# Eleven middle turns of a convolution pipeline rolled into a hardware loop, and the strip copies issued ahead of the early output pieces

## The chip, the cores and the metric

The kernel runs on one core of one Trainium2 chip. The metric is the device time of that core in microseconds. Three runs of the kernel before gave a median of 6067.41 us (6065.23 to 6071.65).

## What is computed

The input x holds 16 samples of 128 channels of 160 x 160 pixels, all float32. For each sample:

```python
x_proj = einsum('bchw,oc->bohw', x, proj_w)            # 128 -> 64 channels
att1 = _route(x_proj, ..., [dw1_w3, dw1_w5], dilation=1)     # one of 2 depthwise convolutions
att2 = _route(att1, ..., [dw2_w7, dw2_w9, dw2_w11], dilation=3)  # one of 3
out = concatenate([att1, att2], axis=1)
att = [out.mean(channels), out.max(channels)] -> 7x7 convolution -> sigmoid
gate = att[:, 0:1] + att[:, 1:2]
return out * gate + x
```

`_route` takes the mean of its input over the pixels, forms logits from it, and the largest picks the convolution for that sample.

## The kernel before

The work is written out by hand for each engine, with semaphores between the engines. A pipeline runs over the 16 samples in 18 turns, s = 0 to 17. In turn s the kernel projects sample s and computes its first convolution (conv1), computes the second convolution (conv2) of sample k = s-1, computes the gate of sample m = s-2 and finishes the second half of its output, and finishes the first half of the output of sample n = s-3. A full turn takes about 353 us.

The order inside a turn on TensorE: the projection as 30 fills, f = 0 to 29 (six blocks b of x, five fills k each: `project` L943 and the transposes of `turn_x` L952; the maps of conv2 are turned at L964 after the ninth fill); the small routing matmuls (L987, L994) and the spatial 7x7 convolution (`spatial`, L1017); conv1 (L1007, L1008) mixed with the output pieces (`finish2` L1038, `finish1` L1049); then conv2 (L1070) in 16 groups. conv2 already runs in hardware loops: `repeat(pe, 0, 6, groups)` and, in turns with early pieces, `repeat(pe, 6, 8, groups_and_pieces)`.

The first half of an output is finished in 16 pieces u. For each piece, attention data `at` is loaded from the scratch tensor `nat_d` and input data `xa` from x; VectorE multiplies by the gate (`gate1`, L1393), TensorE transposes (L1049), VectorE adds (`finish1`, L1402), and the piece is stored. Six of them, u = 0 to 5 (EARLY), are done during the last two passes of conv2: those are the early pieces. Their loads and stores are issued by SyncE (SP): `begin_early` issues `at` for u = 0, 1 and `xa` for u = 0, 1, 2; then `early_pieces` goes through u = 0 to 5, each time loading `at` u+2 (L488), storing piece u (L501), and loading `xa` u+2 (L495) once an older store has landed. On VectorE the order of this stretch is fixed:

```python
gate1(m, 0)
gate1(m, 1)
for u in range(EARLY):
    if u in (2, 3):
        reduce2(k, 1, u - 2)
    finish1(m, u)
    if u + 2 < EARLY:
        gate1(m, u + 2)
```

After it come the remaining reductions of conv2 (L1295, L1303) and `spread1` (L1283), which ends the turn of VectorE. GpSimd waits for `spread1` in `store_map1` (L674, L675), which ends its own turn; in the next turn it issues the loads of x for the blocks 3, 4 and 5 (L630).

The strips: when conv1 of sample s is stored in `nat_d` (6.55 MB: 160 x 160 pixels of 64 channels), `make_strips` (L531) copies all of it from `nat_d` to `strip_d`, DRAM to DRAM, with 18 DMAs of SP. They are read in the middle of the next turn, by `land` (L471), after `wait_alone(sp, strip_stored, SST * s)`. At the head of the next turn SP runs `store_map2` (two loads L423, twelve stores L432) and `load_maps` (L438), whose data VectorE takes in `combine` (L1328) before it sums block 5 of x (`take_x`, L1196) and finishes the statistics for the routing.

Every wait has a value that depends on s. All 18 turns are written out, so today these values, and all addresses that depend on s, are constants in the instructions.

Of the kernel before, what the change touches and what calls it, by code (L numbers as in the profile page):

```python
# [73 lines left out]
def conv_block(nc, x, proj_w, w1, b1, w2, b2, att1_w, att1_b, att2_w, att2_b, sp_w, sp_b, out):  # L74
    B = x.shape[0]
    ctx = ExitStack()
    with ctx:
# [188 lines left out]
        def wait_alone(eng, s, value):  # L266

            if isinstance(value, int) and value <= 0:
                return
            eng.wait_ge(s, value)  # L270
            eng.sem_inc(waits_met)
# [28 lines left out]

        def samples(eng, body):

            for s in range(B + 2):
                body(Turn(s))

        def neg_step(ap, count):
# [48 lines left out]
        def xf_count(m, u):  # L355

            return X2[u % 2] * m + (32 * (u // 2 + 1) if u < 4 else 80)

        def row_groups(r):

            return ((0, 48), (48, 6 if r == 0 else 5))
# [4 lines left out]
        def _(sp):  # L366
# [47 lines left out]
            def store_map2(m):  # L414

                for mm in range(2):
                    wait_alone(sp, map2_evac, 6 * m + 3 * mm + 3)
                    if mm == 0:
                        if isinstance(m, int) and m == 0:
                            sp.wait_ge(s_zeroed, 16 * NZ)  # L420
                        wait_alone(sp, map1_stored, 64 * (m + 1))
                        for k in range(2):
                            sp.dma_start(m1[64 * k:64 * k + 48, :, :],  # L423
                                         bass.AP(map1_d.tensor, m * (2 * 168 * W) + k * 168 * W, [[W, 48], [SPB * W, 4], [1, W]])
                                         ).then_inc(min_loaded, 16)
                    for cg in range(2):
                        for k in range(3):
                            n = 10 if (cg, k) == (1, 2) else 30
                            dst = bass.AP(map2_d.tensor, m * (2 * 168 * W) + (mm * 168 + 3) * W + 90 * cg + 30 * k,
                                          [[18 * W, BR], [W, 18], [1, n]])  # L430
                            src = Mt[k:NT:3, mm, 540 * cg:540 * cg + 540].rearrange("p (r j) -> p r j", j=30)[:, :, 0:n]
                            sp.dma_start(dst, src).then_inc(map2_stored, 16)  # L432

            def load_maps(m):
                wait_alone(sp, map2_stored, MP2 * (m + 1))
                wait_alone(sp, sp_mm, 2 * m)
                for k in range(2):
                    sp.dma_start(minc[64 * k:64 * k + 48, :, 3:3 + W],  # L438
                                 bass.AP(map2_d.tensor, m * (2 * 168 * W) + k * 168 * W, [[W, 48], [SPB * W, 4], [1, W]])
                                 ).then_inc(min_loaded, 16)  # L440

            def load_xf(m, u):
                for par in range(2 if u < 4 else 1):
                    n = min(ROWS2, H - 36 * u - 18 * par)
                    sp.dma_start(xf[u % 2][64 * par:64 * par + 64, 0:n * W],
                                 x[m, C2:C, 36 * u + 18 * par:36 * u + 18 * par + n, :].rearrange("c h w -> c (h w)")
                                 ).then_inc(xf_loaded[u % 2], 16)

            def store_xf(m, u):
                sp.wait_ge(f2_add, 45 * m + 9 * (u + 1))  # L450
                for par in range(2 if u < 4 else 1):
                    n = min(ROWS2, H - 36 * u - 18 * par)
                    sp.dma_start(out[m, C2:C, 36 * u + 18 * par:36 * u + 18 * par + n, :].rearrange("c h w -> c (h w)"),
                                 xf[u % 2][64 * par:64 * par + 64, 0:n * W]).then_inc(out2_stored[u % 2], 16)

            def load_gate(m):
                wait_alone(sp, gate_sum, m + 1)
                sp.dma_start(gate_d[m, 0:H, :].rearrange("(b i) w -> i b w", i=SPB),
                             sg[:, 0, :].rearrange("p (b w) -> p b w", w=W)).then_inc(gate_stored, 16)
                wait_alone(sp, gate_stored, 16 * (m + 1))  # L460
                for cg in range(2):
                    for k in range(3):
                        n = 10 if (cg, k) == (1, 2) else 30
                        src = bass.AP(gate_d.tensor, m * (168 * W) + 90 * cg + 30 * k, [[18 * W, BR], [W, 18], [1, n]])
                        dst = Gt[k:NT:3, 540 * cg:540 * cg + 540].rearrange("p (r j) -> p r j", j=30)[:, :, 0:n]
                        sp.dma_start(dst, src).then_inc(g2_loaded, 16)
# [16 lines left out]
            def load_x2(s):  # L483

                sp.dma_start(xsb[2][:, :, :], x[s, :, 2 * ROUT1 - 2:2 * ROUT1 + 30, :]).then_inc(x_loaded[2], 16)
# [17 lines left out]
            def begin_early(m):  # L503
                for u in range(2):
                    early_load_at(m, u)
                for u in range(3):
                    early_load_xa(m, u)
# [12 lines left out]
            def make_strips(s):  # L520
                wait_alone(sp, landed, LND * s)
                if isinstance(s, int) and s == 0:
                    sp.wait_ge(s_zeroed, 16 * NZ)
                for p in range(3):
                    for p0, n in row_groups(p):
                        d0 = p * BK * 54 * 1920 + p0 * 1920
                        f0 = s * (PIX * C2) + (p + 3 * p0) * W * C2
                        for do, fo, strips, run in ((54 * 1920, 15 * C2, 4, 1920), (15 * C2, 0, 1, 960), (5 * 54 * 1920, 135 * C2, 1, 1600)):
                            mid = [[54 * 1920, strips]] if strips > 1 else []
                            mid2 = [[1920, strips]] if strips > 1 else []  # L530
                            sp.dma_start(bass.AP(strip_d.tensor, d0 + do, [[1920, n]] + mid + [[1, run]]),  # L531
                                         bass.AP(nat_d.tensor, f0 + fo, [[3 * W * C2, n]] + mid2 + [[1, run]])).then_inc(strip_stored, 16)

            def load_g1(m):
                wait_alone(sp, pr_ready, 16 * m)
                sp.dma_start(G1[:, :, :, :].rearrange("p u r j -> p (u r) j"),
                             bass.AP(gate_d.tensor, m * (168 * W), [[10, PX1], [800, 32], [1, 10]])).then_inc(g1_loaded, 16)

            def turn(t):
                s, m = t.s, t.m  # L540
                if t.two:
                    store_map2(m)
                    load_maps(m)
                    load_gate(m)
                    load_xf(m, 0)
                    wait_alone(sp, g2_mm, m + 1)
                    load_xf(m, 1)
                    if not t.new and not t.conv2:
                        load_g1(m)
                    if t.conv2:  # L550
                        wait_alone(sp, strip_stored, SST * s)
                    for u in range(NU2):
                        store_xf(m, u)
                        if t.conv2:
                            land(s - 1, u)
                        if u < 3:
                            wait_alone(sp, out2_stored[u % 2], xf_count(m, u))
                            load_xf(m, u + 2)
                    if t.conv2:
                        land(s - 1, 5)  # L560
                elif t.conv2:

                    sp.wait_ge(s_ones, 1)
                    wait_alone(sp, strip_stored, SST * s)
                    for bc in range(BK):
                        land(s - 1, bc)
                if t.new:
                    store_att1(s)
                if t.two and (t.new or t.conv2):
                    load_g1(m)  # L570
                if t.new:
                    wait_alone(sp, att1_stored, ST1 * (s + 1))
                    wait_alone(sp, red1_steps, s + 1)
                    if t.early:
                        begin_early(m)
                    if t.next:
                        load_x2(s + 1)
                    if t.early:
                        early_pieces(m)
                    make_strips(s)  # L580

            samples(sp, turn)
            for q in range(2):
                sp.wait_ge(out2_stored[q], X2[q] * B)
# [931 lines left out]
```

## Time and profile before

| | |
|---|---|
| median of three runs | 6067.41 us |
| the profiled execution's own time | 6065.23 us |
| its span, first to last instruction | 6063.4 us |
| TensorE matmuls busy | 4839.7 us (80%) |
| VectorE, ScalarE, GpSimd busy | 52%, 47%, 17% |
| mean granted TensorE clock | 0.881 |
| DMA | mean 212 GB/s |

Busy time is the union of an engine's instructions; instructions that only wait, branch, compute a register or issue a DMA are not in it. In a row of a timeline the first number is the start in us from the span's start, the second the duration of the merged instructions, and the bracket at the end the engine's idle time before it and what ended it. "issue" means that nothing that the profile shows was waited for. The turn that the timelines show is s = 6; its conv2 starts at 2227.86 us, and turn 7 starts on TensorE at 2340.72 us.

### The profile page before, as it was taken

To read this page: it belongs to the slowest core of one execution; us is meant where nothing else is said; L and a number is where in the kernel's file an instruction comes from. 1 tells how busy PE (TensorE), PEld (TensorE's weight loads), DVE (VectorE), ACT (ScalarE), POOL (GpSimd) and SP (SyncE) were. 2 spreads that over 40 slices of the span, in tenths; PEclk is the share of its full clock that TensorE was granted. 3 is DMA by queue.
4 is the path that set the end of the run, shared out by engine and by line. 5 is a ranking of instruction groups with operands and counts; after the bars stand their busy time and mean duration, and the time that the engine had idled before them with its cause. 6 is when DMAs were issued, how large, how long until landed. Compare 5 with 4: busy or idle time off the path is not lost.

```text
span 6063.4 us, 156224 instructions
## 1 busy us (share of the span) xinstructions
PE 4839.7 (80%) x62816; PEld 3258.9 (54%) x62816; DVE 3152.8 (52%) x3931; ACT 2834.7 (47%) x5378; POOL 1053.2 (17%) x1574
## 2 busy tenths in 40 slices
PE   5678888888888888888888888788888889884453
PEld 2237464655747455474746546474654747464442
DVE  3315446454755645475564646556454755645345
ACT  3455454545545454544545544454545445451120
POOL 2001011111212111121211111121111112111322
PEclk9889898898989889898989989898898989897675
DMA  9655777878988787898878788887878888786957
GB/s 228 191 145 180 191 178 223 222 220 216 256 209 212 221 220 217 217 257 213 214 224 220 223 210 251 210 215 223 217 220 211 257 214 209 220 201 177 223 128 193
DMA packets 1033175, 1284.55 MB, mean 212 GB/s; under 512 B 670750, under 2 KB 865737, under 8 KB 1001886
## 3 DMA queue, kind: packets, MB, share of 16 engines
q1 hardware_dynamic: 899468, 723.43, 50.1%
q0 software_dynamic: 64304, 410.01, 21.4%
q10 hardware_dynamic: 69026, 146.11, 9.2%
q8 instruction: 234, 3.83, 0.3%
q14 instruction: 143, 1.16, 0.1%
HBM read 950.16 MB, written 456.70 MB: 232 GB/s over the span
## 4 chain that ended last, share of the span: by engine, by line
PE 52%; DMA 19%; SPq 8%; DVE 8%; issue 7%; ACT 3%; ACTq 2%; POOL 1%; DVEq 0%; POOLq 0%
PE psC L1070 19%; PE psA L1007 10%; PE psA L1008 10%; SPq L432 6%; DMA out_dram<-RX 5%; DMA RX<-in_x_dram 5%; DMA RX<-w_d 4%; PE psB L1038 4%; PE psA L943 3%; PE psB L1049 3%; PE psB L1017 2%; DVE RX L1379 2%; DMA map_d<-RX 2%; PE psB L952 1%; DVE MM L1295 1%
## 5 line engine op out<-in xcount | busy, mean ns | idle before, releaser
L1070 PE MATMUL psC<-RX 61*60 61x96 f32 (+7 forms) x49152 | 1492.2, 269 | 257.5 <-issue 112.9
L1070 PEld LDWEIGHTS psC<-RX 61*60 61x60 f32 x49152 | 1423.7, 135 | 324.4 <-issue 310.7
L860 ACT ACTIVATE L<-psC 124x120 f32 (+4 forms) x2048 | 394.8, 287 | 910.4 <-PE psC L1070 865.8
L1007 PE MATMUL psA<-X,RX 128*128 128x240 f32 x1280 | 639.9, 589 | 126.5 <-ACT RX L825 125.1
L667 POOL COPY RX<-RX 64x720 f32<-64x720 f32 x512 | 438.9, 863 | 1708.4 <-DMA RX<-w_d 1705.6
L1038 PE MATMUL psB<-ident,L 124*128 124x124 f32 x2160 | 417.7, 336 | 321.9 <-DVE RX L1379 279.0
L830 ACT ACTIVATE X<-psA,bias 128x246 f32<-128x246 f32 x1024 | 636.8, 735 | 57.2 <-issue 22.7
L1295 DVE TENSOR_REDUCE MM<-L 124x135 f32<-124x2160 f32 (+1 forms) x192 | 535.3, 2843 | 233.7 <-ACT L L860 233.7
L1008 PE MATMUL psA<-X,RX 128*128 128x240 f32 x1280 | 632.4, 583 | 0.0
L1379 DVE TENSOR_TENSOR RX<-psB,RX 128x360 f32<-128x360 f32 (+7 forms) x1200 | 366.3, 351 | 473.3 <-DMA RX<-in_x_dram 242.4
L850 ACT ACTIVATE RX<-L 128x1080 f32 (+1 forms) x256 | 543.2, 2129 | 132.3 <-DMA L<-strip_d 132.2
L943 PE MATMUL psA<-RX,projt 128*64 128x512 f32 x1600 | 466.3, 664 | 167.6 <-DMA RX<-in_x_dram 111.3
L1271 DVE TENSOR_REDUCE MM<-X 128x246 f32<-128x15744 f32 x16 | 264.8, 16553 | 590.2 <-ACT X L830 590.2
L819 ACT ACTIVATE RX<-RX 32x640 f32<-32x640 f32 x320 | 234.0, 736 | 696.8 <-PE psA L1008 557.8
L1038 PEld LDWEIGHTS psB<-ident,L 124*128 124x128 f32 x2160 | 292.7, 173 | 470.4 <-issue 444.7
L783 ACT ACTIVATE RX<-psA 128x512 f32<-128x512 f32 x480 | 287.4, 599 | 464.9 <-PE psA L943 422.2
L952 PEld LDWEIGHTS psB<-ident,RX 128*128 128x128 f32 x1920 | 210.4, 146 | 461.4 <-ACT RX L783 326.5
L1007 PEld LDWEIGHTS psA<-X,RX 128*128 128x128 f32 x1280 | 270.4, 223 | 336.2 <-issue 311.3
L1008 PEld LDWEIGHTS psA<-X,RX 128*128 128x128 f32 x1280 | 285.9, 223 | 228.8 <-issue 207.5
L1007 PE MATMUL psA<-X,MM 128*128 128x240 f32 x768 | 383.5, 588 | 15.1 <-ACT MM L825 15.1
L1008 PE MATMUL psA<-X,MM 128*128 128x240 f32 x768 | 379.6, 583 | 0.0
L952 PE MATMUL psB<-ident,RX 128*128 128x128 f32 x1920 | 329.0, 296 | 52.0 <-ACT RX L783 50.2
(122 smaller groups left out, 4802.6 us busy)
## 6 DMA issues: line engine op xcount, KB each, us to landing
RX<-in_x_dram POOLq DMA_DIRECT2D x48, 2560.0 KB, 18.6
RX<-w_d ACTq DMA_DIRECT2D x512, 180.0 KB, 4.2
RX<-in_x_dram SPq DMA_DIRECT2D x128, 720.0 KB, 10.1
out_dram<-RX SPq DMA_DIRECT2D x128, 720.0 KB, 10.3
nat_d<-X SPq DMA_DIRECT2D x320, 280.0 KB
L<-strip_d SPq DMA_DIRECT2D x192, 405.0 KB, 12.4
strip_d<-nat_d SPq DMA_DIRECT2D x48, 1440.0 KB
RX<-nat_d POOLq DMA_DIRECT2D x130, 400.0 KB, 6.5
```

Of the source, the lines that this page charges most:

```text
L667: nc.gpsimd.tensor_copy(w2t[j][64:128, :, :], w2t[j][0:64, :, :]).then_inc(w2_doubled, 1)
L830: ins = nc.scalar.activation(X[:, :, :, c:c + 1].rearrange("p b t c -> p (b t c)"), psA[pair % 2][:, ch * N1:(ch + 1) * N1], ACT.Identity, ...
L850: nc.scalar.activation(binf[q].rearrange("p (c f n) -> p c f n", c=G, f=5), Lc[:, :, bass.ds(g * G, G)].rearrange("p (n f) c -> p c f n", ...
L860: ins = nc.scalar.activation(dst[:, 0:NU2 - par, 15 * r:15 * r + nq, par, :], src[:, par:BR:2, :, :], ACT.Identity)
L943: ins = nc.tensor.matmul(o, projt[:, :], xsb[b][:, :, w0:w0 + FW], start=True, stop=True)
L952: ins = nc.tensor.transpose(psB[(b + k) % 2][:, 128 * i:128 * i + 128], xc[f % XCR][:, 128 * i:128 * i + 128], ident[:, :])
L1007: nc.tensor.matmul(o[:, :, 0:T1], w[:, ch, 96:224], rhs, start=True, stop=False, skip_group_check=True)
L1008: ins = nc.tensor.matmul(o[:, :, 1:1 + T1], w[:, ch, 224:352], rhs, start=False, stop=True, skip_group_check=True)
L1038: ins = nc.tensor.transpose(psB[t % 2][:, 124 * f:124 * f + 124], L[0:124, slot * C2:slot * C2 + 128], ident[0:124, 0:124])
L1070: ins = nc.tensor.matmul(o[:, :, 0:kk, a:b], w2t[2 * q + p][rows, ch, z:z + PB], src[rows, 2 * p + ch, 0:nf, 3 * cg + dc:3 * cg + dc + kk, ...
L1295: nc.vector.tensor_reduce(dst[0:124, mm, :].rearrange("p (f b k) -> p f b k", f=9, k=3)[:, :, par:BR:2, :], src[:, :, 0:NU2 - par, :, par, ...
L1379: return nc.vector.tensor_tensor(d, view(psB[t % 2][rows, :], 64 * g0 + c0, sdims), d, ALU.add)
```

## The change

Two edits. First, `samples`, which calls the body of each engine once per turn, writes out only the turns 0 to 3 and 15 to 17, and runs the turns 4 to 14 as a hardware loop of 11 passes with s in a register. Each engine has its own loop, and no engine waits for another one at its end. Second, in SP's turn the strip copies are issued before `early_pieces` instead of after it; `begin_early` and the load of the next sample's block 2 stay ahead of both.

```diff
         def samples(eng, body):
 
-            for s in range(B + 2):
+            for s in range(4):
+                body(Turn(s))
+            with eng.Fori(4, B - 1) as s:
+                body(Turn(s))
+            for s in range(B - 1, B + 2):
                 body(Turn(s))
...
                     if t.early:
                         begin_early(m)
                     if t.next:
                         load_x2(s + 1)
+                    make_strips(s)
                     if t.early:
                         early_pieces(m)
-                    make_strips(s)
```

The second edit holds for all turns that project a sample; early pieces exist in the turns 2 to 15.

## Rows read from the trace of the kernel before

**Rows 1.** The page, parts 1 and 3: busy time by engine; a DMA queue.

```profile
PE 4839.7 (80%) x62816; PEld 3258.9 (54%) x62816; DVE 3152.8 (52%) x3931; ACT 2834.7 (47%) x5378; POOL 1053.2 (17%) x1574
...
q8 instruction: 234, 3.83, 0.3%
```

**Rows 2.** The waits of TensorE over the span: us in total, times, longest.

```profile
PE psB L1038 <- DVE RX L1379: 279.0, 202, 12.7
...
PE psC L1070 <- issue: 112.9, 112, 4.3
PE psA L943 <- DMA RX<-in_x_dram: 111.3, 33, 9.5
```

**Rows 3.** Timeline of SP, end of turn 6 and start of turn 7.

```profile
2289.24 0.59 SPq L485 DMA_DIRECT2D X<-in_x_dram  x1
2301.79 0.31 SPq L488 DMA_DIRECT2D X<-nat_d  x1
...
2343.29 12.53 SPq L531 DMA_DIRECT2D strip_d<-nat_d  x18
...
2360.84 25.73 SPq L432 DMA_DIRECT2D map_d<-RX  x12
```

**Rows 4.** Timeline of TensorE, conv2 of turn 6 and start of turn 7.

```profile
2245.61 0.90 PE L1070 MATMUL psC<-RX 61*60 61x80 f32 x14 [3.65 <-issue]
...
2260.38 10.66 PE L1070 MATMUL psC<-RX 61*60 61x135 f32 x384 [0.38 <-POOL RX L667]
...
2326.10 0.91 PE L1049 MATMUL psB<-ident,X 80*128 80x80 f32 x10
...
2340.72 1.08 PE L943 MATMUL psA<-RX,projt 128*64 128x512 f32 x4
```

**Rows 5.** Timeline of VectorE, early pieces of turn 6 to statistics of turn 7.

```profile
2313.98 1.48 DVE L1393 TENSOR_TENSOR X<-X,G 80x1280 f32<-80x1280 f32 x1
...
2323.62 4.25 DVE L1295 TENSOR_REDUCE MM<-L 124x135 f32<-124x2160 f32 x2
...
2340.93 1.06 DVE L1402 TENSOR_TENSOR X<-psB,X 128x400 f32<-128x400 f32 x2 [0.75 <-DMA X<-in_x_dram]
...
2351.76 3.13 DVE L1283 COPY RX<-MM 28x240 f32<-28x240 f32 x8
...
2395.95 0.82 DVE L1328 TENSOR_TENSOR minc<-RX,minc 48x640 f32<-48x640 f32 x1 [9.46 <-DMA minc<-map_d]
```

**Rows 6.** DMA issues of the span: count, KB each, median us from issue to landing.

```profile
X<-in_x_dram SPq DMA_DIRECT2D x16, 2560.0 KB, 18.6
...
RX<-map_d SPq DMA_DIRECT2D x32, 120.0 KB, 19.6
minc<-map_d SPq DMA_DIRECT2D x32, 120.0 KB, 2.6
```

**Rows 7.** One stretch of the strips: us, busy by engine, PEclk, DMA share, GB/s.

```profile
2345.00:2360.00 15.00, 14.92 (x84) 6.57 (x83) 12.67 (x24) 9.32 (x17) 3.47 (x6) 1.00 0.96 312
```

**Rows 8.** Timeline of TensorE, projection and statistics of turn 7.

```profile
2373.33 1.98 PE L943 MATMUL psA<-RX,projt 128*64 128x512 f32 x4 [6.49 <-DMA RX<-in_x_dram]
...
2402.78 0.27 PE L987 MATMUL psA<-stats,projt 128*64 128x25 f32 x2 [1.30 <-DVE stats L1201]
```

**Rows 9.** Timeline of GpSimd, end of turn 6 and start of turn 7.

```profile
2355.57 0.68 POOL L674 DMA_DIRECT2D map_d<-RX  x1 [24.41 <-DVE RX L1283]
...
2357.96 1.08 POOL L630 DMA_DIRECT2D RX<-in_x_dram  x2
```

**Rows 10.** Line L278, the hardware loops' ends: count, duration in ns min/median/max.

```profile
L278 PEldq FUSED_REGOPS  x119: 50/50/50, 499.1 to 5490.8; - x119
...
L278 PEldq COMPARE_BRANCH  x119: 76/208/235, 518.0 to 5502.8; - x119
...
L278 POOLq COMPARE_BRANCH  x105: 40/45/50, 506.1 to 5496.2; - x105
```

**Rows 11.** Timeline of TensorE, turn 16, which projects nothing.

```profile
5552.61 9.55 PE L1017 MATMUL psB<-minc,wsp 112*104 112x320 f32 x28 [28.69 <-DVE minc L1331]
```

## The prediction

> **What bounds the kernel now.** I began with the page: TensorE's matmuls are busy 80% of the span, no other engine over 54% [rows 1]. So time is won or lost where TensorE idles, and in a repeating turn of about 353 us every microsecond comes back 14 times or so. Second, TensorE's waits over the span [rows 2]. The largest, the chain of output pieces in L1038, is not touched. The one for x in the projection, 111.3 us in 33 waits, is some 7 us a turn, and the strips may have a part in it. The 112.9 us under "issue" in conv2 are, as the timeline shows, met where conv2's code is run for the first time in a turn: 3.65 us before one block of it, against 0.38 us between two passes of the loop afterwards [rows 4]. I come back to that. Third, the timelines of SP, TensorE, VectorE and GpSimd over one turn's end, since both edits act there: what is SP's order, who waits for SP's loads, and who waits for those. Last, the DMA issues, for how long a transfer takes from issue to landing, alone and behind others.
>
> **What the strips do to the queue.** They are 6.55 MB. While they run almost alone the core moves 312 GB/s with the DMA engines 96% busy [rows 7], so they take 6.55 / 0.312 = 21 us at the least, and the queue is full in that time. What SP issues behind them waits: the two 120 KB loads of L423, issued 3 us behind the strips, take a median of 19.6 us to land, while 120 KB loads of the same shape later in the turn take 2.6 us [rows 6]. The twelve small stores behind them take 25.73 us to issue [rows 3], and VectorE waits 9.46 us for what they lead to [rows 5]. The Trainium skill (DMA: Bandwidth & Descriptors, "Queues, rings and completion order") has each DMA engine take the descriptors of one issuer's ring in ring order, which agrees with the 19.6 us; were it otherwise, the first cost below would be near nothing.
>
> **Second edit, the cost (A).** Now SP issues the load of block 2 at 2289.24, `at` for piece 2 at 2301.79, and the strips only at 2343.29 [rows 3]. After the change the strips are issued from 2290 to 2302.5 (12.53 us), and `at` 2 right behind them. Its issue is hardly later, its landing is. Block 2's load, ahead of the strips, lands 18.6 us after its issue [rows 6], at 2308. Then come the strips, in a stretch in which ScalarE loads conv2 weights: four loads of 184 KB (64 x 720 floats) for each 11 us pass [rows 4], 67 GB/s. In 25 us at 312 GB/s go 7.8 MB, which are the strips and 1.2 MB of weights. So `at` 2 lands at about 2308 + 25 + 1 = 2334.
>
> VectorE now starts `gate1` of piece 2 at 2313.98 [rows 5], so it will be held 20 us at an instruction behind which everything else of the early pieces is queued in order: `finish1` 1, `gate1` 3, a reduction, `finish1` 2, `gate1` 4, a reduction, `finish1` 3, `gate1` 5, `finish1` 4 and 5. That is four `gate1` of 1.48, two reductions of 4.25 and five `finish1` of 1.06 [rows 5], 19.7 us. It ends at 2354 instead of at 2342.0 (2340.93 + 1.06). TensorE has `finish1` 2 at 2326.10 now [rows 4], between groups of conv2, and can't pass it: it gets it at about 2336, then has two groups and three more pieces left, and ends with VectorE. Everything that ends the turn (reductions, `spread1` at 2351.76, GpSimd's map store at 2355.57 [rows 5, 9]) is late by the same amount. So A = +12 us in each of the 14 turns 2 to 15: +168. Bounds: if the strips get the full 312 GB/s, 4 us less: 8. If they are slowed by a fifth more, 16. If nothing waits behind them, 0; rival one.
>
> **B, the other things in conv2's tail.** The weight loads now share the engines with the strips. The loads are issued four pairs ahead, and while TensorE is held by the piece they catch up, so I take 1 us a turn, bounds 0 and 4 (a pass now hides all but 0.38 us [rows 4]): +14.
>
> **C, the gain in the next turn.** The strips no longer run against the loads of x. GpSimd issues blocks 3 and 4 at 2357.96 [rows 9]; block 3 makes TensorE wait 6.49 us [rows 8]. In these 15 us it lands, 2.6 MB, where 312 GB/s would take 8.4 us; the strips' last 10 us are in between. I take 4 us off this wait, and 0.7 for the first fills behind it, which take 1.98 instead of 1.08 us [rows 4, 8]. The maps arrive earlier, so VectorE's 9.46 us of idle move out from in front of block 5's sum, and the 1.30 us before the routing go [rows 5, 8]. C = -6 us a turn, bounds -3 and -10, 13 times: -78.
>
> **D, once.** Turn 16 projects nothing; TensorE stands 28.69 us before the spatial convolution for the same maps [rows 11]. The twelve stores, at the 0.7 us in which a strip is issued now (12.53 / 18), take 8 instead of 25.73 us [rows 3]; some of the 17 us is needed for their landing anyway: -12.
>
> **First edit, the loop's end (E).** No instruction of the body is added or dropped. In conv2's loops a backward branch costs TensorE 208 ns and a few register operations [rows 10], 0.38 us of idle in all [rows 4]. But those loops are short. The body of a turn is not: 62816 matmul and as many weight-load records, and 234 packets of 16 KB of code on queue 8 [rows 1], nearly 15 a turn, fetched anew each turn. The branch from the end of the turn goes to code that was left 350 us before. The nearest row for reaching code that isn't there yet is the 3.65 us [rows 4], the row for code that is there 0.38. A branch to far code is like the former: I take 2.5 us on TensorE, since a little of it lies under work already queued. GpSimd has the same jump exactly between its map store and the loads of blocks 3 and 4 (2355.57 to 2357.96 [rows 9]), the loads for which TensorE waits: another 2.5 us, in the same wait that C shortens. ScalarE's jump runs beside TensorE's; VectorE's and SP's lie before waits for the maps turned at the ninth fill. Ten backward jumps x 5 us = +50; bounds 10 x 0.3 = 3 and 10 x 8 = 80.
>
> The Trainium skill (Runtime: NRT & Kernel Launch, "Instruction fetch mechanics") says that a taken branch out of the present window stalls until the target page has been fetched, and advises full unrolling. That speaks against this edit; no row of before shows such a branch, and by the 3.65 us alone E would be 73.
>
> **F, registers.** Every wait value and DRAM address that depends on s gets computed: 50 ns for such an operation on TensorE [rows 10], and the like elsewhere. Most lie where the engine waits anyway. Where the chain is bare (the routing steps, SP's issues between two loads) I take 1.5 us a turn, 11 turns: +16. Bounds 0, and 6 a turn if conv2 feels it, where the 0.38 us between passes show that the sequencer has no more lead at that place [rows 4].
>
> **The sum.** 168 + 14 - 78 - 12 + 50 + 16 = +158 on the profiled execution's 6065.2, that is 6223, and with the 2 us by which the median of the runs lies above it 6225 us, 2.6% slower.
>
> **Rivals.**
> One, faster: the strips fill DMA time that is spare and the early loads don't suffer. For it: the DMA engines are not full in conv2's tail, and C and D are real gains. Against it: the 19.6 us [rows 6]. It decides if A is under about 2 us a turn. With A and B at 0 and the loop as summed: -78 - 12 + 66 = -24, 6043 us. Chance 0.08.
> Two, the strips are out of the way sooner, or the delay is half absorbed, A = 6: 84 + 14 - 78 - 12 + 66 = +74, 6141 us. For it: the slack of 10 us that the piece has today between `gate1` at 2313.98 and TensorE at 2326.10 [rows 4, 5]. Chance 0.2.
> Three, the loop is the larger cost: 8 us a jump, and registers in conv2 at 6 us a turn: 168 + 14 - 78 - 12 + 80 + 66 = +238, 6305 us. For it: TensorE's sequencer without lead between passes. Chance 0.15.
> Four, the loop costs almost nothing, E + F = 10: +102, 6169 us. For it: the jump may fall under waits that A makes. Chance 0.12.
>
> **The numbers.** The forecast, 6190 to 6270, has 0.4; 0.05 is left for the rest. I predict 6225 us. The range, 6100 to 6325, takes in rivals two, three and four and leaves out one. What a measurement here can tell from no change is about 0.2%, 12 us. Slower by more than that 0.88, within it 0.04, faster 0.08.
>
> **What the profile after would show.** A: L488's landings for u = 2 some 30 us after their issue, and TensorE idle some 10 us before its third early piece, for VectorE L1393. C: the wait of L943 for x down to 2 to 5 us, and L423's loads landing in 3 us instead of 19.6. E: in the turns 5 to 14, and not in 3 or 16, idle time under "issue" of 1 to 4 us at TensorE's first L943, and GpSimd's gap before L630 longer; about as many code packets as before. F: the routing steps and SP's issues a little further apart. I am wrong if the early loads land as fast behind the strips as before them, or if the jumps of the five engines add up along one chain instead of lying side by side.

## The result and the profile after

The changed kernel took 6258.64 us in the median of four runs (6242.81 to 6264.0), against 6068.57 us before in the same comparison. The ratio is 1.03 with a 95% interval of 1.0277 to 1.0323: 190 us, or 3.0%, slower. The profiled execution's span is 6246.9 us. The lines that follow the edited function have numbers 4 higher than before: L943 is L947, L1070 is L1074, L1393 is L1397 on the compute engines, L488 is L492 on SP.

The page of the changed kernel, parts 1 and 3 (as [rows 1]); queue 14, also of kind instruction, had 143 packets and 1.16 MB before:

```profile
PE 4902.2 (78%) x62816; PEld 3305.9 (53%) x62816; DVE 3144.4 (50%) x3931; ACT 2831.7 (45%) x5378; POOL 1030.5 (16%) x1574
...
q8 instruction: 259, 4.24, 0.3%
q14 instruction: 230, 1.88, 0.1%
```

The same instructions on every engine, and more code fetched: 25 packets more on queue 8 and 87 more on queue 14. The same 62816 matmuls keep TensorE busy 62.5 us longer, at a mean granted clock of 0.873 instead of 0.881; where that falls is shown below. The waits of TensorE over the span (as [rows 2]):

```profile
PE psB L1042 <- DVE RX L1383: 283.2, 208, 14.7
PE psC L1074 <- issue: 154.7, 132, 4.2
PE psB L1053 <- DVE X L1406: 149.3, 44, 11.2
...
PE psA L947 <- DMA RX<-in_x_dram: 50.1, 28, 9.8
PE psA L947 <- issue: 43.2, 10, 5.4
```

The chain of output pieces in L1042 is as it was. The wait for x fell from 111.3 to 50.1 us. In exchange conv2's code waits rose from 112.9 to 154.7, the wait of the early pieces' transposes for VectorE (L1053) from 68.7 to 149.3, and there is a new line: ten stalls of 4.3 us at the projection that no other work explains. Ten is the number of jumps back.

SP at the end of turn 6 (as [rows 3]), timeline of the changed kernel:

```profile
2340.41 0.43 SPq L489 DMA_DIRECT2D X<-in_x_dram  x1
2341.19 19.12 SPq L535 DMA_DIRECT2D strip_d<-nat_d  x18
2360.67 0.34 SPq L492 DMA_DIRECT2D X<-nat_d  x1
...
2428.32 19.10 SPq L436 DMA_DIRECT2D map_d<-RX  x12
```

The strips took 19.12 us to issue instead of 12.53, behind the load of block 2 and the eight early loads. It takes both: in turn 15, which has the early loads and no block 2, they took 12.71 us, and in turn 1, which has block 2 and no early loads, 12.92. VectorE in the same stretch (as [rows 5]):

```profile
2382.95 1.49 DVE L1397 TENSOR_TENSOR X<-X,G 80x1280 f32<-80x1280 f32 x1 [22.96 <-DMA X<-nat_d]
...
2406.70 1.06 DVE L1406 TENSOR_TENSOR X<-psB,X 128x400 f32<-128x400 f32 x2 [4.39 <-DMA X<-in_x_dram]
```

It stood 22.96 us for `at` of piece 2, and once more 4.39 us for the last `xa`. TensorE (as [rows 4, 8]):

```profile
2366.11 1.56 PE L1074 MATMUL psC<-RX 61*60 61x80 f32 x53 [2.68 <-issue]
...
2384.98 1.60 PE L1053 MATMUL psB<-ident,X 80*128 80x80 f32 x10 [4.54 <-DVE X L1406]
...
2407.13 3.68 PE L947 MATMUL psA<-RX,projt 128*64 128x512 f32 x8 [4.21 <-issue]
...
2435.29 1.08 PE L947 MATMUL psA<-RX,projt 128*64 128x512 f32 x4 [0.31 <-DMA RX<-in_x_dram]
...
2464.26 0.38 PE L991 MATMUL psA<-stats,projt 128*64 128x25 f32 x2 [2.87 <-DVE stats L1205]
```

From top to bottom: a wait under "issue" in conv2 while the strips move, which I read as code that arrives late, the piece that VectorE holds, the jump, the wait for block 3 of x that has all but gone (6.49 before), and a wait for the statistics that grew (1.30 before).

**Where in the turn.** A turn can be cut by the first TensorE instruction of each kind. The table has the means over the turns 4 to 14 of the profiled executions, in us, the experiments' below included: from the first projection matmul to the statistics; to conv1; to the last piece of `finish2`; to conv2; to the first early piece; to the next turn's projection.

| | to statistics | to conv1 | to last finish2 | to conv2 | to first early piece | to next turn | turn |
|---|---|---|---|---|---|---|---|
| before | 63.2 | 15.3 | 95.5 | 68.2 | 80.5 | 30.5 | 353.1 |
| changed | 56.9 | 16.3 | 95.5 | 68.8 | 81.5 | 50.0 | 369.0 |
| strips_only | 56.8 | 15.5 | 96.3 | 68.2 | 79.7 | 46.5 | 363.1 |
| loop_only | 60.2 | 16.3 | 95.6 | 69.1 | 82.3 | 35.4 | 359.0 |
| loop_again | 58.8 | 16.4 | 95.2 | 68.9 | 81.9 | 36.3 | 357.5 |
| regs_flat | 64.2 | 15.5 | 96.0 | 68.6 | 81.9 | 30.4 | 356.6 |
| all_between | 55.6 | 15.5 | 96.2 | 68.1 | 81.0 | 47.1 | 363.5 |
| third_between | 57.5 | 15.1 | 96.5 | 68.3 | 80.7 | 31.6 | 349.7 |
| strips_once | 55.7 | 15.7 | 95.9 | 68.2 | 81.5 | 29.3 | 346.2 |

The whole loss sits between the first early piece and the next turn, +19.5 us, and a third of it is given back ahead of the statistics, -6.3 us. A column moves by about 1 us between kernels that do the same there (79.7 to 81.5 in the fifth, without registers), so smaller differences in it say little.

Not all of the +19.5 us is idle time. In that stretch TensorE's busy time for the same matmuls is 27.8 us a turn before, 32.8 in the changed kernel and 31.7 in strips_only, at mean granted clocks of 0.975, 0.798 and 0.807. The third early piece and the group of conv2 behind it, turn 6 of strips_only, and then the same group before:

```profile
2391.79 1.60 PE L1049 MATMUL psB<-ident,X 80*128 80x80 f32 x10 [8.85 <-DVE X L1402]
2393.35 7.08 PE L1070 MATMUL psC<-RX 61*60 61x135 f32 x192
```

```profile
2326.94 5.40 PE L1070 MATMUL psC<-RX 61*60 61x135 f32 x192
```

TensorE had stood for 3.24 us and, after 47 more matmuls, for these 8.85 us. The granted clock was 1.00 before, 0.50 from about 2380 to 2397, the lower of its two levels (1.2 and 2.4 GHz), and 1.00 again behind that. From the third early piece to the next turn the busy time is 14.14 us before (clock 1.00) and 16.76 in strips_only (0.84).

### The profile page after: what moved, and what is told of

It is laid out like the page before. It is cut to its first block, busy times and chain, and to the rows that moved or that the text cites. A ratio compares the mean times of both kernels' runs of the same rounds, so it can differ in the third digit from the quotient of the medians.

```text
span 6246.9 us, 164652 instructions
## 1 busy us (share of the span) xinstructions
PE 4902.2 (78%) x62816; PEld 3305.9 (53%) x62816; DVE 3144.4 (50%) x3931; ACT 2831.7 (45%) x5378; POOL 1030.5 (16%) x1574
## 4 chain that ended last, share of the span: by engine, by line
PE 34%; DMA 23%; SPq 21%; issue 9%; DVE 8%; ACT 2%; ACTq 1%; POOL 1%; DVEq 0%; POOLq 0%
SPq L485 12%; PE psA L1011 9%; PE psA L1012 9%; DMA X<-nat_d 6%; DMA out_dram<-RX 6%; DMA RX<-in_x_dram 5%; PE psC L1074 4%; SPq L535 4%; PE psA L947 3%; PE psB L1042 3%; SPq L436 3%; PE psB L1021 2%; PE psB L1053 2%; DVE MM L1299 2%; PE psB L956 2%
## 5 line engine op out<-in xcount | busy, mean ns | idle before, releaser
L1074 PE MATMUL psC<-RX 61*60 61x120 f32 (+7 forms) x49152 | 1538.6, 273 | 327.9 <-issue 154.7
L1074 PEld LDWEIGHTS psC<-RX 61*60 61x60 f32 x49152 | 1462.0, 137 | 404.4 <-issue 398.3
L671 POOL COPY RX<-RX 64x720 f32<-64x720 f32 x512 | 416.4, 816 | 1828.5 <-DMA RX<-w_d 1825.2
L1042 PE MATMUL psB<-ident,L 124*128 124x124 f32 x2160 | 413.4, 334 | 323.8 <-DVE RX L1383 283.2
L834 ACT ACTIVATE X<-psA,bias 128x246 f32<-128x246 f32 x1024 | 636.9, 735 | 56.6 <-issue 30.5
L947 PE MATMUL psA<-RX,projt 128*64 128x512 f32 x1600 | 462.9, 662 | 138.5 <-DMA RX<-in_x_dram 50.1
L1042 PEld LDWEIGHTS psB<-ident,L 124*128 124x128 f32 x2160 | 290.6, 172 | 471.3 <-issue 445.9
L1397 DVE TENSOR_TENSOR X<-X,G 80x1280 f32<-80x1280 f32 x126 | 190.5, 1522 | 444.1 <-DMA X<-nat_d 434.9
## 6 DMA issues: line engine op xcount, KB each, us to landing
RX<-in_x_dram POOLq DMA_DIRECT2D x48, 2560.0 KB, 16.4
L<-strip_d SPq DMA_DIRECT2D x192, 405.0 KB, 12.4
```

The source lines that it names most:

```text
L671: nc.gpsimd.tensor_copy(w2t[j][64:128, :, :], w2t[j][0:64, :, :]).then_inc(w2_doubled, 1)
L834: ins = nc.scalar.activation(X[:, :, :, c:c + 1].rearrange("p b t c -> p (b t c)"), psA[pair % 2][:, ch * N1:(ch + 1) * N1], ACT.Identity, ...
L947: ins = nc.tensor.matmul(o, projt[:, :], xsb[b][:, :, w0:w0 + FW], start=True, stop=True)
L1042: ins = nc.tensor.transpose(psB[t % 2][:, 124 * f:124 * f + 124], L[0:124, slot * C2:slot * C2 + 128], ident[0:124, 0:124])
L1074: ins = nc.tensor.matmul(o[:, :, 0:kk, a:b], w2t[2 * q + p][rows, ch, z:z + PB], src[rows, 2 * p + ch, 0:nf, 3 * cg + dc:3 * cg + dc + kk, ...
```

## The experiments

**loop_only and loop_again: the first edit alone.** `samples` as in the changed kernel, `make_strips(s)` behind `early_pieces(m)` as before.

> The first edit alone: the turns 4 to 14 as a hardware loop, the strips behind the early pieces as before. My theory: a jump at the end of each pass costs TensorE 2 to 4 us (the changed kernel shows 4.21 us of idle under issue there) and little else is on the path, with 1 to 2 us a turn for registers: +45 to +75 us, 6110 to 6145 us. Rival (the loop costs nothing that the other edit's waits do not make): 6065 to 6080 us. Rival (registers in every wait cost as much as the jump): over 6150 us, with the groups of the second convolution further apart throughout.

Measured: ratio 1.0084 (1.0062 to 1.0106), 51 us. The loop costs something by itself, so its rival of no cost is out. But the stall of the jump and the cost don't match:

```profile
2356.99 3.68 PE L947 MATMUL psA<-RX,projt 128*64 128x512 f32 x8 [4.28 <-issue]
2386.21 1.08 PE L947 MATMUL psA<-RX,projt 128*64 128x512 f32 x4 [1.22 <-DMA RX<-in_x_dram]
...
2415.46 0.27 PE L991 MATMUL psA<-stats,projt 128*64 128x25 f32 x2 [2.98 <-DVE stats L1205]
```

In this timeline of turn 7 the jump makes 4.28 us of idle time, and the wait for block 3 of x, 6.49 us before, is down to 1.22. GpSimd had issued that load at its own time, so TensorE's late start is mostly handed back: the table's first column falls by 3 to 4 us.

The same kernel was run again beside regs_flat:

> The kernel of loop_only once more, beside regs_flat on one chip: the same 0.7 to 1.0% over before. If the registers are all of the loop's cost it lies within 15 us of regs_flat plus one turn's share.

Measured: 1.0087 (1.0063 to 1.011).

**strips_only: the second edit alone.** All turns written out, `make_strips(s)` ahead of `early_pieces(m)`.

> The second edit alone: all turns written out, the strips issued ahead of the early pieces. My theory: 8 to 10 us a turn over 14 turns remain after the gain in the projection, +110 to +140 us, 6175 to 6210 us, and with the loop alone the two gains add up to the +190 of both within 20 us. Rival (the two edits make each other worse, since the strips delay the fetch of the code that the jump needs): the two alone add up to less than 150 us.

Measured: 1.0198 (1.0173 to 1.0223), 120 us. With the loop's 1.0084 the product is 1.0284, inside the interval of the changed kernel (1.0277 to 1.0323). So the two edits add up to 171 of the 190 us, and a worsening of one by the other, if there is any, is under what these intervals can tell. Where it was lost, VectorE of this kernel, turn 6:

```profile
2389.36 1.89 DVE L1393 TENSOR_TENSOR X<-X,G 80x1280 f32<-80x1280 f32 x1 [23.50 <-DMA X<-nat_d]
```

The load it waited for was issued at 2366.29. The landing times of DMAs issued between 2355 and 2389, first those of L488 on SP's queue (400 KB each), then those of L846, the conv2 weights on ScalarE's queue (180 KB each):

```profile
DMA to landing us min/median/max: 19.8/21.4/23.0
```

```profile
DMA to landing us min/median/max: 5.7/6.8/7.9
```

In the same stretch and on the same 16 DMA engines, what stood behind the strips in their own queue took three times as long as what came by another queue. Its greater size is not the reason: over the whole span of the kernel before, the 84 loads of L488 take a median of 6.1 us. The core moved 309 GB/s from 2366.3 to 2389.3, so those 23 us are 7.1 MB. The Trainium skill (DMA: Bandwidth & Descriptors, "Queues, rings and completion order") has an engine go round between the queues that have work, and take one queue's descriptors in ring order; these two rows agree with both halves of it.

**loop_pairs: fewer jumps.**

```diff
-            with eng.Fori(4, B - 1) as s:
-                body(Turn(s))
-            for s in range(B - 1, B + 2):
+            with eng.Fori(2, 7) as h:
+                body(Turn(2 * h))
+                body(Turn(2 * h + 1))
+            for s in range(B - 2, B + 2):
                 body(Turn(s))
```

> The loop alone, with two turns in its body: the turns 4 to 13 in 5 passes, so 4 jumps back where there were 10, and 10 turns with registers where there were 11. If the jump is the cost, the loss of the loop alone falls to some 45% of what it is (for +60 us: +27). If the registers are the cost, it stays at 90% of it (+54).

Measured: 1.009 (1.0065 to 1.0114), 55 us. With fewer than half of the jumps nothing was saved. That pointed to the registers.

**regs_only: an attempt to have registers without jumps.**

```diff
             for s in range(B + 2):
-                body(Turn(s))
+                if 4 <= s < B - 1:
+                    with eng.Fori(s, s + 1) as r:
+                        body(Turn(r))
+                else:
+                    body(Turn(s))
```

> The strips as before, and each of the turns 4 to 14 in a hardware loop of its own that is passed once: all wait values and addresses that depend on s come from registers, as in the changed kernel, but no turn ends in a jump back. If registers are the loop's cost (the loop with two turns in its body lost as much as the one with one), this loses about as much: +40 to +60 us. If the jumps are (4.3 us of idle at each), it is within 15 us of before.

Measured: 0.9988 (0.9972 to 1.0003). It tells less than I wanted. The first lines of the pages of this kernel, and of loop_only:

```profile
span 6063.7 us, 156389 instructions
```

```profile
span 6126.1 us, 164652 instructions
```

Before has 156224 instructions. A loop that is passed once has had its register replaced by the constant, so only the loop's frame was added, 165 instructions, and it costs nothing. The question of the registers stayed open.

**regs_flat: registers without jumps.** Each engine loads a zero from SBUF, and s is that register plus a constant.

```diff
+            eng.wait_ge(zero_set, 1)
+            z = eng.value_load(zt[0:1, 0:1], min_val=0, max_val=1)
+            for s in range(4, B - 2):
+                body(Turn(z + s))
```

> No loop over turns and the strips as before, but each engine reads a zero from SBUF into a register once, and the turns 4 to 13 are written out with s = that register + a constant, so that all their wait values and addresses are computed at run time and no jump back is made. From loop_only (10 jumps, 11 turns with registers, +50 us) and loop_pairs (4 and 10, +55 us) the registers should be all of it, some 5 us a turn: +40 to +60 us. If instead it is the code fetched after jumps, within 15 us of before.

Measured: 1.0038 (1.0025 to 1.0051), 23 us for 10 turns, 2.3 us a turn. It has 163523 instructions, nearly those of the loop, so here the registers are in. They cost half of what I expected, and neither of the two theories alone holds. Their largest share is in conv2. The timeline of TensorE in regs_flat shows how; one of the regular passes:

```profile
2278.52 10.75 PE L1079 MATMUL psC<-RX 61*60 61x135 f32 x384 [0.44 <-issue]
```

The gap between two passes is 0.44 us, where before had 0.38 [rows 4] and, in the next two passes of turn 6, 0.28 and 0.31; the pass itself is 10.75 instead of 10.66. From the start of one regular pass to the next it is 11.23 us in the mean of the turns 4 to 13, and 11.00 before; loop_only, loop_pairs and the changed kernel have 11.24 as well, strips_only 11.00. With eight passes a turn that makes at most some 1.8 of the 2.3 us, an estimate, since the first and the last passes have other waits. The code grew as well: 240 packets on queue 8 and 188 on queue 14, to 234 and 143 before.

From 51 and 53 us of the loop alone, 11 turns at 2.3 us leave some 27 us for 10 jumps, 2.7 us each. From loop_pairs, 55 less 23 leave 32 us for 4 jumps, 8 us each. The intervals (about 13 us for each of the kernels) hardly let both be one price. That both kinds of cost exist is shown; how the price of a jump goes with the length of the body is not settled.

**third_between: a part of the strips where the queue has room.**

```diff
                     if u + 2 < EARLY:
                         wait_alone(sp, pr_ready, 16 * m + u + 1)
                         early_load_at(m, u + 2)
+                    if u == 0:
+                        make_strips(s, (0,))
                     early_store(m, u)
...
-                    make_strips(s)
+                    make_strips(s, (1, 2) if t.early else (0, 1, 2))
```

> No loop. A third of the strips (the 6 DMAs of p = 0, 2.2 MB, 7 us of the full rate) is issued right behind the at load of piece 2, where the DMA engines of the kernel before are half idle, the rest behind the early pieces. Theory (what the strips delay is what counts): the next at load has 6 us of slack, so the early pieces lose 0 to 2 us a turn, and the projection behind gains 1 to 3: 6030 to 6075 us. Rival (any strip ahead of the pieces is a loss in proportion to its size): a third of the second edit's loss, 6100 to 6115 us.

Measured: 0.9914 (0.9892 to 0.9935), 6017 us, faster than before and far from the rival. The early stretch lost 1.1 us and the projection gained 5.7. TensorE's waits of this kernel:

```profile
PE psA L946 <- DMA RX<-in_x_dram: 57.4, 30, 9.8
```

Of 111.3 us before, a third of the strips takes 54 away and all of them, in strips_only, 69 (to 42.6).

**third_ahead: the same third, one step earlier,** `make_strips(s, (0,))` just ahead of `early_pieces`.

> No loop. The same third of the strips as in third_between, issued one step earlier, ahead of the at load of piece 2. Theory (the loads behind the strips in SP's queue are what loses): at of piece 2 lands 7 us later than before and VectorE, which has some 5 us of slack there, takes 2 to 4 us more a turn than in third_between: 6040 to 6080 us. Rival (only the volume moved and the stretch it moves to matter): the same as third_between, 6010 to 6025 us.

Measured: 0.9934 (0.9912 to 0.9957), 6035 us. In the middle it is 0.2% behind third_between, less than the theory gave, and the two intervals overlap: the direction fits, the proof is missing.

**all_between: all strips behind the load of piece 2.** As third_between, with `(0, 1, 2)` at the inner place.

> No loop. All 18 strip DMAs behind the at load of piece 2 and ahead of everything else of the early pieces. Theory (what is queued behind the strips and needed first decides): at of piece 2 is in time, at of piece 3 now is 15 to 20 us late, one group of the second convolution later than in strips_only, so the loss is some 5 us a turn less than there: 6100 to 6150 us. Rival (the strips' traffic as such slows this stretch: weight loads, code): the same as strips_only, 6175 to 6205 us.

Measured: 1.0232 (1.0201 to 1.0262), no better than strips_only. My expectation fell. VectorE, turn 6:

```profile
2344.92 1.57 DVE L1397 TENSOR_TENSOR X<-X,G 80x1280 f32<-80x1280 f32 x1
...
2371.41 1.49 DVE L1397 TENSOR_TENSOR X<-X,G 80x1280 f32<-80x1280 f32 x1 [18.63 <-DMA X<-nat_d]
```

Piece 2 is in time and piece 3 is held for 18.63 us. But the load of piece 2 can't be issued before the first `gate1` is done, so the strips start later against the pieces too, 9 us ahead of the first piece (2333.79 on SP, 2342.80 on TensorE) instead of 19 (2344.70 and 2364.13), and their end moves by as much as is won. The held load lands 28.6 us after the first early piece here and 25.2 us in strips_only, and VectorE has one piece less to do behind it. So my reading is that it isn't the one load that counts but the moment at which the queue is free again, against the work that still needs it. Whether it is the rival's traffic as such that slows the stretch is not told apart by this run, whose 6207 us are close to what the rival said; third_between, where 2.2 MB more traffic in the stretch cost 1.1 us, speaks against it.

**two_between: two thirds among the pieces,** p = 0 as in third_between, p = 1 behind the last `xa` load (u = 3), p = 2 at the end.

> No loop. p = 0 of the strips behind the at load of piece 2, as in third_between, p = 1 behind the last loads of the early pieces and ahead of the last three stores, p = 2 behind all. If the next turn's loads of x still suffer from the strips, this gains another 1 to 2 us a turn over third_between: 5990 to 6010 us. If that wait is already gone (3 us a turn were left), or the late stores hold up the next turn, it is the same or slower: 6015 to 6035 us.

Measured: 0.9886 (0.9858 to 0.9914), 6007 us. It is the fastest version that does all the work, 1.1% under before and 4% under the changed kernel. Against third_between the intervals overlap.

**strips_once: what the strips cost at all.**

> No loop. The strips are copied for sample 0 alone and used again for all samples, which leaves out 15 of 16 strip copies (the second convolution then reads the wrong sample). It shows what the strips cost where they stand in the kernel before: the ceiling of what moving them can give. Theory: the 6 to 7 us a turn that the changed order gains in the projection, so 5965 to 5990 us. If it is under 5950 us the strips cost elsewhere too; if it is near third_between (6017 us), the third moved there has taken nearly all.

Measured: 0.9829 (0.9802 to 0.9856), 5970 us. So all that moving the strips could give in the kernel before was about 104 us, most of it ahead of the statistics (63.2 to 55.7 us a turn), and two_between takes 67 of it. This run also corrects a reading of mine: with no strips in the queue, the map loads of L423 still land late, while the maps read back later take 4.3 us:

```profile
RX<-map_d SPq DMA_DIRECT2D x32, 120.0 KB, 14.1
minc<-map_d SPq DMA_DIRECT2D x32, 120.0 KB, 4.3
```

## Why the prediction was right or wrong

**A, the late early pieces.** The mechanism was the one that I described: `at` of piece 2 is held behind the strips, VectorE stands at it for 22.96 us (I had 20), with everything else of the early pieces behind it, and GpSimd and the end of the turn follow. The size was off: +12 us a turn predicted, +16 in strips_only. The landing of `at` 2 was not the reason. I had it at 2334, 106.3 us after conv2's start, and in the mean of the turns 4 to 14 VectorE takes it 106.6 us after that start in strips_only and 107.6 in the changed kernel (85.8 before), although SP took 18 to 22 us to issue the strips where I had 12.53. (My working had 1.2 MB of weights in 25 us; at its own 67 GB/s it is 1.7 MB, which would have made the landing 2 us later.) The term that was too small is the one behind it: 19.7 us of work, added up as if nothing in it waited. From `gate1` 2 to the end of the last `finish1` VectorE took 23.0 us in strips_only and 24.7 in the changed kernel. In turn 6 of the latter it waited 1.39 us for another `at` and 4.39 us for the last `xa`; the corresponding waits in strips_only are 0.67, 0.30 and 2.64 us.

What I put at nothing is TensorE's clock: 2.6 us a turn more of busy time between the third early piece and the next turn in strips_only. Most of it probably lies beside VectorE's chain, as TensorE still waits 1.00 us for VectorE ahead of the last piece there, but no run separates the two.

**The evidence for it was misread.** I took L423's 19.6 us against 2.6 [rows 6] as what stands behind the strips pays. strips_once has 14.1 us without any strips there, and only some 5 us were the strips'. What is left goes with GpSimd's loads of x: the last pair, in turn 17, which has none, lands in 2.4 and 2.6 us. I forecast that L423 would land in 3 us; it was 14.3. The conclusion held because the queue does keep its order, as the 19.8 to 23.0 against 5.7 to 7.9 us show, not because of that row.

**B, the rest of conv2's tail.** 1 us a turn predicted. TensorE's waits for the doubled weights rose from 74.8 to 105.0 us over the span, but nearly all of this goes with the loop: strips_only has 80.6, 0.4 us a turn, and loop_only 109.2. What the strips did raise is conv2's wait under "issue", 112.9 to 153.9 us in strips_only against 104.0 in loop_only, which I had not named; it falls where TensorE is held by the third piece anyway.

**C, the gain in the projection.** -6 us a turn predicted, -6.4 measured in strips_only. Inside it, the wait for x fell by some 5 us a turn (111.3 to 42.6 over 13 turns) where I had 4, and the wait before the routing went as forecast, from 19.5 us over the span to 2.5. That it is 2.87 us in the changed kernel is the loop's doing: loop_only has 29.4 us over the span.

**D, turn 16.** -12 us predicted. TensorE's wait for the maps [rows 11] is now

```profile
5740.77 10.69 PE L1021 MATMUL psB<-minc,wsp 112*104 112x320 f32 x28 [18.51 <-DVE minc L1335]
```

10.2 us shorter. The way there was another than mine, though: the twelve stores that I had at 8 us still take 19.10 in turn 7 (the SP timeline above). The second edit in all: +92 us predicted, +120 measured, and the step that made the difference is A.

**E, the jump.** On TensorE I took 2.5 us and the row says 4.21, above even the 3.65 that I called its nearest row. On GpSimd I took another 2.5 us, and it is at most 0.8. Its timeline after (as [rows 9]):

```profile
2423.54 0.53 POOL L679 DMA_DIRECT2D map_d<-RX  x1
2424.84 0.55 POOL L634 DMA_DIRECT2D RX<-in_x_dram  x1 [0.78 <-PE psA L947]
```

There are 0.78 us between its last store of one turn and the first load of the next, with the jump in between, 0.78 to 0.81 at all ten jumps, and none in the kernel before; regs_flat, which doesn't jump, has about 0.4 in most turns. The two errors cancel in the sum, 5 us a turn, by luck. What I did not see at all is that a stall ahead of a wait is handed back by it: with the loop alone, the wait for x returns 3 to 4 of the jump's 4.3 us. In the changed kernel C has used up that wait, and to the statistics it takes 56.9 us with the loop and 56.8 without. Something comes back elsewhere: on top of strips_only the loop adds only 3.5 us between the first early piece and the next turn, where it adds 4.9 and 5.8 by itself, and TensorE's waits for VectorE's additions at the early transposes and at the projection fell from 195.1 and 27.9 us in strips_only to 149.3 and 7.3. So the loop costs 5.9 us a turn there, and 5.9 and 4.4 by itself, no difference that these runs can tell. The Trainium skill (Runtime: NRT & Kernel Launch, "Instruction fetch mechanics") warns of just this stall at a taken branch and advises unrolling; the trace agrees, with 4.21 us on TensorE and the growth of the code packets by 19 on queue 8 and 42 on queue 14 from regs_flat to loop_only (240 and 188 to 259 and 230, 10 jumps).

**F, registers.** 1.5 us a turn predicted, 2.3 measured. I placed them in the routing steps and SP's issues; the larger part is in conv2 (11.23 us a pass instead of 11.00), where I had seen that the sequencer has no lead between passes and then used it for the upper bound only.

**The sum.** +158 predicted, +190 measured: the second edit gave 28 us more, chiefly by the 19.7 us in A that measured 23.0. The first edit, +66 predicted, is 51 and 53 us by itself and, as the ratio of 1.03 to 1.0198, 1.0% or some 60 us on top of the other. Of the rivals, the faster one is out by strips_only, and so is the half-absorbed delay of rival two, at +16 us a turn. Rival four, a loop that costs almost nothing because the jump falls under waits, happens to a part of the jump in both kernels, but the 51 to 60 us in all put it out. Rival three, with 146 us for the loop, is out as well: the registers cost more than I summed, 2.3 us a turn, but not 6, and all the jumps together less than my 50 us, 27 to 32.

## What to carry to other kernels

When a bulk transfer is moved forward in a queue, list what is issued behind it and when each is needed; the cost is the time until the queue is empty again, counted from the issue of what is already in it, less the slack of the first consumer, and it reaches every instruction behind that consumer on its engine. Add the waits that remain in that chain, and look at the granted clock after the stall. The same bytes can be cut up and put into the gaps: a third of these strips moved forward, instead of all, turned a loss of 2% into a gain of 0.9%. And a stall can't be priced at its own place: look for the waits behind it that give it back. Another part of the change may have taken one of them away and made a new one.

## What the runs showed of the hardware

- A jump back to code left some 350 us earlier stopped TensorE for 4.1 to 5.4 us at each of ten jumps in the changed kernel (3.7 to 4.5 in loop_only); within conv2's short loops a jump leaves 0.3 to 0.4 us. GpSimd's jump took at most 0.8 us.
- A hardware loop passed once leaves no register arithmetic behind (156389 instructions against 156224) and costs nothing.
- Eighteen strip DMAs took 12.4 to 13.0 us to issue behind eight early loads alone (turn 15) or a 2560 KB load alone (turn 1), and 17.7 to 21.9 us behind both (turns 2 to 14 of strips_only and of the changed kernel).
- Waits on registers, in place of constants, made a regular pass of conv2's 384 matmuls 11.23 us instead of 11.00.
- After TensorE had stood for 3.24 and 8.85 us, the granted clock was 0.50 and a group of 192 matmuls took 7.08 us instead of 5.40.
- Two queues of hardware DMAs in one stretch of 309 GB/s: 20 to 23 us to landing behind the strips (400 KB loads), 6 to 8 us beside them (180 KB loads).
